# Shifted block with slots innermost, and the masked block written into the same buffer

## The edit

`xnegT` is a view of the same buffer `xneg` with the slot index innermost (stride 4 bytes) and the feature outside (stride 120 bytes). ScalarE's shift writes through it, and the maximum reads through it. The masked block, by VectorE for block 0 and by ScalarE for block 1, is written into it as well instead of back into `xblk[r]`, and the sum reads it there. The buffer's order is now shift, maximum, masked block, sum, for each of the two blocks: a new semaphore `max_done` holds the masked block until the maximum is done, and `neg_used` is given by the sum. In VectorE's list the product and the sum of block 0 stand ahead of `pairs_ahead(1)`.

```diff
--- before.py
+++ after.py
@@ -158,6 +158,7 @@
         erow = hotf[2][0:1, 0:NB]
         erow_i = hotf[3][0:1, 0:NB].bitcast(i32)
         d32 = xneg[:, :, :].rearrange("p k f -> p (k f)")[:, 0:NU * J].bitcast(i32)
+        xnegT = xneg[:, :, :].rearrange("p k f -> p (k f)").rearrange("p (f k) -> p f k", k=K)
         xneg_row = xneg[:, :, :].rearrange("p k f -> p (k f)")
         lim = xneg_row[:, 1600:1602]
         tcnt = xneg_row[:, 1610:1612]
@@ -213,6 +214,7 @@
         blk_used = [sem("blk_used0"), sem("blk_used1")]
         mask_ready, neg_done, own_done, neg_used, feat_ready = sem("mask_ready"), sem("neg_done"), sem("own_done"), sem("neg_used"), sem("feat_ready")
         fchain = sem("fchain")
+        max_done = sem("max_done")
         mchain = sem("mchain")
 
         xa_in, xf_in, stored = sem("xa_in"), sem("xf_in"), sem("stored")
@@ -516,7 +518,7 @@
                         act.wait_ge(neg_used, 2 * n + r)
                 step = -(-K // BITES)
                 for k in range(q * step, min(K, (q + 1) * step)):
-                    last = nc.scalar.activation(xneg[:, k, :], xblk[r][:, k, :], ACT.Identity,
+                    last = nc.scalar.activation(xnegT[:, :, k], xblk[r][:, k, :], ACT.Identity,
                                                 bias=neg[:, r, k:k + 1])
                 if q == BITES - 1:
                     last.then_inc(neg_done, 1)
@@ -526,10 +528,10 @@
                 if q == 0:
                     act.wait_ge(mask_ready, 2 * n + r + 1)
                     act.wait_ge(blk_in[r], 16 * (n + 1))
-                    act.wait_ge(neg_done, 2 * n + r + 1)
+                    act.wait_ge(max_done, 2 * n + r + 1)
                 step = -(-K // BITES)
                 for k in range(q * step, min(K, (q + 1) * step)):
-                    last = nc.scalar.activation(xblk[r][:, k, :], xblk[r][:, k, :], ACT.Copy,
+                    last = nc.scalar.activation(xnegT[:, :, k], xblk[r][:, k, :], ACT.Copy,
                                                 scale=mask[:, r, k:k + 1])
                 if q == BITES - 1:
                     last.then_inc(own_done, 1)
@@ -1050,15 +1052,18 @@
 
             def block_max(n, r):
                 dve.wait_ge(neg_done, 2 * n + r + 1)
-                reduce(part[:, r, 1, :], xneg[:, :, :].rearrange("p k f -> p f k"), AX.X, ALU.max).then_inc(neg_used, 1)
+                reduce(part[:, r, 1, :], xnegT, AX.X, ALU.max).then_inc(max_done, 1)
 
             def block_own(n, r):
+                dve.wait_ge(max_done, 2 * n + r + 1)
                 chain(fchain, n)(
-                    tt(xblk[r][:, :, :], xblk[r][:, :, :], pmask.unsqueeze(2).to_broadcast([P, K, F]), ALU.mult))
+                    tt(xnegT.rearrange("p f k -> p k f"), xblk[r][:, :, :], pmask.unsqueeze(2).to_broadcast([P, K, F]), ALU.mult))
 
             def block_sum(n, r):
                 copy(bnow[:, r:r + 1], tile_of(brow[:, r, :], n + 1))
-                reduce(part[:, r, 0, :], xblk[r][:, :, :].rearrange("p k f -> p f k"), AX.X, ALU.add).then_inc(blk_used[r], 1)
+                reduce(part[:, r, 0, :], xnegT, AX.X, ALU.add).then_inc(neg_used, 1)
+                dve.wait_ge(neg_used, 2 * n + r + 1)
+                dve.sem_inc(blk_used[r], 1)
 
             def features(link, n, t, s, m):
 
@@ -1124,10 +1129,9 @@
 
                 if T:
                     block_max(i - 1, 0)
-                pairs_ahead(1)
-                if T:
                     block_own(i - 1, 0)
                     block_sum(i - 1, 0)
+                pairs_ahead(1)
                 pairs_ahead(2)
                 if E_:
                     stage_out(i - 3)
```

## The computation

```python
out1 = jax.ops.segment_sum(edge_attr, col, num_segments=n)
cnt = jax.ops.segment_sum(jnp.ones((edge_attr.shape[0], 1), edge_attr.dtype), col, num_segments=n)
out2 = jax.ops.segment_max(edge_attr, col, num_segments=n)
out2 = jnp.where(cnt > 0, out2, jnp.zeros_like(out2))
out3 = out1 / jnp.maximum(cnt, 1.0)
h = jnp.concatenate([x, out1, out2, out3, u[batch]], axis=1)
h = jax.nn.relu(h @ W1 + b1) @ W2 + b2
```

## Baseline

| what | value |
|---|---|
| time, median of 3 runs | 2527.6 us (2527.49 to 2527.88) |
| profiled execution: time | 2526.98 us |
| profiled execution: span | 2525.0 us |
| PE busy | 2040.6 us (81%) |
| DVE busy | 2023.5 us (80%) |
| ACT busy | 1701.8 us (67%) |
| POOL busy | 1671.3 us (66%) |
| from one tile to the next (third bite of the first shift, 1499.80 to 1547.63) | 47.8 us |

### One profiled run, no edit

The page is one execution under the profiler, slowest core; times in us unless marked ns, Lnnn a source line. Parts: engine busy times, 40 slices in busy tenths (PEclk is TensorE's granted clock), DMA queues, the critical chain, the costliest instruction groups (busy, mean ns, idle before and its releaser), DMA issues.

```text
span 2525.0 us, 59178 instructions
## 1 busy us (share of the span) xinstructions
PE 2040.6 (81%) x15756; PEld 1928.3 (76%) x15757; DVE 2023.5 (80%) x3115; ACT 1701.8 (67%) x5995; POOL 1671.3 (66%) x1741
## 2 busy tenths in 40 slices
PE   0035988988888888898898888988988988888887
PEld 0025878878878888788888888878878878888887
DVE  8937788888888888887887878888888888888883
ACT  3416777777777777767767767767767777777773
POOL 5767766766767766766666666666667766667720
PEclk9996999999999999999999999999989999999999
DMA  8757544544544444444444444444544544444420
GB/s 155 230 185 213 167 141 134 164 147 138 164 144 145 159 146 152 147 140 154 144 139 146 153 139 141 157 139 137 160 140 141 161 147 142 154 142 148 156 89 10
DMA packets 185620, 373.08 MB, mean 148 GB/s; under 512 B 87292, under 2 KB 120444, under 8 KB 175628
## 3 DMA queue, kind: packets, MB, share of 16 engines
q0 software_dynamic: 92512, 330.35, 41.7%
q1 hardware_dynamic: 85950, 35.58, 5.7%
q10 hardware_dynamic: 7120, 6.71, 0.8%
HBM read 389.48 MB, written 12.85 MB: 159 GB/s over the span
## 4 chain that ended last, share of the span: by engine, by line
DVE 37%; issue 35%; DVEq 15%; PE 8%; POOL 3%; ACT 2%; DMA 1%; POOLq 0%; ACTq 0%
DVE part L1061 10%; DVE xblk L1057 6%; DVEq L1041 4%; DVEq L248 3%; PE acc L675 3%; POOL rows L432 2%; DVEq L1032 2%; DVEq L1033 2%; DVE pv L1041 2%; PE pF L675 2%; PE pB L675 2%; PE pTA L675 1%; DVE lnb L886 1%; DVEq L1036 1%; DVE agg L1033 1%
## 5 line engine op out<-in xcount | busy, mean ns | idle before, releaser
L432 POOL DMA_INDIRECT rows<-hsplit,sidx x1568 | 1490.0, 950 | 679.1 <-issue 441.4
L519 ACT ACTIVATE xneg<-xblk,neg 128x96 f32<-128x96 f32 x2940 | 812.5, 369 | 219.8 <-DVE part L1053 145.7
L675 PE MATMUL acc<-rows,hot 128*128 128x256 f16 x3920 | 577.3, 314 | 322.0 <-DVE agg L1033 269.9
L675 PEld LDWEIGHTS acc<-rows,hot 128*128 x3920 | 489.6, 150 | 390.8 <-issue 340.5
L675 PE MATMUL pB<-h1T,Wih 128*128 128x128 f32 x4704 | 565.4, 280 | 2.8 <-ACT zT L597 2.1
L675 PEld LDWEIGHTS pB<-h1T,Wih 128*128 128x128 f32 x4704 | 554.5, 197 | 5.2 <-issue 3.9
L1053 DVE TENSOR_REDUCE part<-xneg 128x96 f32<-128x2880 f32 x98 | 508.6, 5190 | 35.7 <-ACT xneg L519 16.0
L1061 DVE TENSOR_REDUCE part<-xblk 128x96 f32<-128x2880 f32 x98 | 506.6, 5170 | 0.0
L532 ACT ACTIVATE xblk<-xblk,mask 128x96 f32<-128x96 f32 x1470 | 399.8, 361 | 0.0
L566 ACT ACTIVATE gio<-pB,gb 128x128 f32<-128x128 f32 x588 | 172.3, 364 | 299.3 <-PE pB L675 294.0
L675 PE MATMUL pB<-featT,W1e 96*128 96x128 f32 x2352 | 280.7, 276 | 0.1
(11 more groups left out here) (151 smaller groups left out, 1744.4 us busy)
## 6 DMA issues: line engine op xcount, KB each, us to landing
rows<-hsplit,sidx POOLq DMA_INDIRECT x1568
Wih<-in_x SPq DMA_DIRECT2D x7, 896.0 KB, 8.8
xa<-in_x SPq DMA_DIRECT2D x49, 128.0 KB
xf<-in_x SPq DMA_DIRECT2D x49, 128.0 KB
out<-ob SPq DMA_DIRECT2D x49, 128.0 KB
hsplit<-W ACTq DMA_DIRECT2D x4, 896.0 KB, 7.0
sidx<-in_src SPq DMA_DIRECT2D x196, 4.0 KB
Wih<-in_wih SPq DMA_DIRECT2D x3, 1024.0 KB, 6.3
```

Source lines behind the costliest of these rows:

```text
L432: pool.indirect_dma_start(rows[q % 2][:, j, :], None, hsplit, bass.IndirectOffsetOnAxis(ap=sidx[:, q, j:j + 1], axis=0)).then_inc(rows_in[ ...
L519: last = nc.scalar.activation(xneg[:, k, :], xblk[r][:, k, :], ACT.Identity, bias=neg[:, r, k:k + 1])
L675: return nc.tensor.matmul(o, l, r, start=a, stop=b)
```

## Forecast, written ahead of the run

Taken as the bound: one round laid end to end through the shared buffer, 55.4 us, about 56 with handoffs, 8 over 47.8; over 49 tiles some 400 us more, 2,930. With possible lengthening, 2,985 us, range 2,860 to 3,180.

## Timing with the edit

Run time went up by 28.1%.

The changed kernel takes 3,238.5 us (median of 4 runs, 3,235.3 to 3,240.3) against 2,527.7 us: a ratio of 1.281, 95% interval 1.279 to 1.283. That is 710.7 us more, 14.5 us for each of the 49 tiles.

A forecast was written before the change was run, and what follows sets the result against it.

The forecast's parts named there:

- the product: Block 0's masking product on VectorE: 3.15 us laid out; at the reduction's rate 5.2 us, 100 us in all.
- the second shift up to the last gate: ScalarE's second fill of the shared buffer, through the last gate: 11.1 us of the round.
- the things that might lengthen the round: Product's writes jumping by 120 bytes (100 us in all), ScalarE's writes jumping, an idler TensorE losing clock; forecast 2,985 after 2,930.
- first shift with two bias steps: Start of the round: ScalarE's shift with two interleaved bias steps, 10.1 us.
- maximum, product, sum of block 0: VectorE's three instructions on the first block, 3 x 3.15 us.
- cell product to the second maximum's start: Stretch after the last gate, from the cell product until the second block's maximum starts: 9.9 us.
- second maximum: VectorE's maximum of the second block, which its masking must now wait for: 3.15 us.
- masking of block 1: ScalarE's masking of the second block, starting only after its maximum, with one copy between: 8.6 us.
- sum of block 1: VectorE's sum that ends the round, which the next tile's first shift must wait for: 3.15 us.
- a loss of clock: A TensorE left idle more may also lose clock; no size given.
- ScalarE's strided writes: Risk that ScalarE's writes, which jump too, lengthen the round; no size given.
- The other side: ScalarE's and TensorE's work overlaps the waits, VectorE's reductions set the round: about 2,330 us; chance of faster 0.06.

## Looking back

### Why the prediction was right in direction and too low

**The main cause, shown.** The changed kernel is slower because one buffer holds the shifted block and the masked block of both blocks, so four fills and four reductions of every tile stand in one closed chain across ScalarE and VectorE, together with the work that the engines' lists put between them. With the shifted block in the new layout and VectorE's work in the order of the kernel before, the kernel took 2,338 us with both masked blocks kept out of the buffer and 3,236 us with both in it; sharing block 0 alone cost 383 us and block 1 alone 484. The part of the change that was an improvement, the slots innermost, makes the kernel 7.5% faster than before when the shift and the maximum alone take it and nothing is shared; the sharing takes that and 711 us more. This is what the prediction forecast: slower, because of that chain, with the second block's masking no longer beside other work. The sum was the wrong part: 2,985 us, at most 3,180. Two of its terms were too small, the product and the second shift up to the last gate, and what was added for the things that might lengthen the round, some 55 us, was far from making up for it.

**Term by term.** The prediction laid one round of the changed kernel end to end at 55.4 us, from rows of the kernel before. One round of the changed kernel, 1838.31 to 1899.61, measured:

| stretch | laid out, us | measured, us |
|---|---|---|
| first shift with two bias steps | 10.1 | 10.2 |
| maximum, product, sum of block 0 | 9.45 | 12.2 |
| second shift up to the last gate | 11.1 | 14.6 |
| cell product to the second maximum's start | 9.9 | 9.0 |
| second maximum | 3.15 | 3.3 |
| masking of block 1 | 8.6 | 8.8 |
| sum of block 1 | 3.15 | 3.2 |
| round | 55.4 | 61.3 |

The shown round is 5.9 us longer than laid out: 2.75 in the first block's three instructions, 3.5 in the second shift up to the last gate, and small differences that nearly cancel. One more term was off: the round of the kernel before was taken as 47.8 us from one tile, but from the first to the last product of block 0 (195.0 to 2,454.4 us, 48 rounds) it averages 47.1, and the changed kernel's 61.6. Of the growth, this hid some 0.7 us a tile, 34 us.

**The product was mis-sized.** Block 0's masking product was laid out at 3.15 us, with 5.2 as a thing that might happen. It took 5.60 us, since its writes jump by 120 bytes; with the change kept and the buffer in its old layout, so that the writes go in order, it took 3.15 us. At 2.45 us a tile on the chain this is about 120 us. It would have been the better guess for the sum: in the kernel before, reductions whose reads jump took two thirds longer than the product in order, though no row there showed what jumping writes cost. The Trainium skill, "SBUF — State Buffer", in its note on cachelines under the DMA port swizzle, says that each access which crosses to a new 16-byte line pays a penalty; VectorE's numbers agree, for reads (5.19 against 3.15 us) and writes (5.60 against 3.15), but ScalarE's writes, 120 bytes apart as well, do not (4.46 against 4.36 us for 16 instructions), and there the measurement decides.

**The second shift up to the last gate was mis-sized, by 3.5 us a tile, about 170 us.** Its 11.1 us were copied from the kernel before, where ScalarE waited for nothing in it; now ScalarE waits 3.2 us in it for the third gate group. TensorE gets there late and slowly: it idles 8.4 us until VectorE, busy with the product and the sum, has prepared the next pairs. The granted clock of three stretches of the changed kernel (start and end, length, busy us and instructions of PE, PEld, DVE, ACT and POOL, then the TensorE clock as a share of 2.4 GHz, DMA share, GB/s): the pairs, the third gate group, the last gate group a round earlier.

```profile
1863.80:1867.20 3.40, 3.38 (x16) 2.69 (x17) 1.33 (x3) 3.40 (x14) 0.00 (x0) 0.50 0.00 0
1867.20:1871.20 4.00, 4.00 (x28) 4.00 (x27) 1.21 (x5) 0.89 (x4) 2.38 (x3) 0.69 0.25 72
...
1810.20:1813.00 2.80, 2.80 (x27) 2.80 (x26) 0.00 (x0) 2.77 (x10) 2.17 (x3) 1.00 0.55 165
```

After the idle stretch the pairs run at 0.50, the 1.2 GHz level, and take 3.60 us instead of 1.91; the 24 gate matmuls behind them take 4.03 instead of 2.84. That is 2.9 us more, which by this one round accounts for most of the 3.5; it is an estimate, since no run holds the clock alone. The prediction named a loss of clock and gave it no price. The Trainium skill, "TensorE: Matmul & The Clock Gate", Part 1, gives these two levels, with the lower one for an idle engine; the trace agrees (0.50 behind the 8.4 us). A further 1.1 us of TensorE's idle time follows a new wait of VectorE, which now waits for its own sum before it frees the gathered block: with block 1 masked in its gathered block again and the changed order kept, the gap of 1.09 us stands behind the sum that has this wait and not behind the other. No run takes that wait out, so what it costs stays open. The moved pairs are not to blame for the late gates, though: with the order put back alone the kernel took 3,236 us, because TensorE then idled 8.3 us one step later, behind ScalarE's copy of the sums, and its gate matmuls took 5.14 us there. The idle time belongs to the chain, not to the place of the pairs.

**What held.** The reductions were forecast at 3.15 us with their reads in order, and took that. ScalarE's strided writes, named as a risk, cost next to nothing: 16 instructions took 4.46 us instead of 4.36.

**The other side.** The prediction said that the time would end near 2,330 us if VectorE's shorter reductions set the round. With the slots innermost for the shift and the maximum, and nothing shared, the kernel took 2,338 us. That the numbers agree is chance: the prediction reckoned with half the gain of four shorter reductions a tile, and here two are shorter and nearly all of their 200 us came through, while TensorE, busy 92% in the middle of the run, is the fuller engine.

### What to carry to other kernels

Before a second product is put into a buffer, write down who fills and who empties it round a whole loop, with the work that each engine's list puts in between, and add up that closed chain: it bounds the round even where every engine is a third idle or more. Judge the parts of a change apart; here a layout worth 7.5% was buried under a reuse of memory that cost 900 us. And when a chain makes an engine idle, reckon that what comes after the idle time can run slower than in the profile before.

### What the runs showed of the hardware

In these runs VectorE pays for a jump on the write side much as on the read side (no other strides were run): a product over 2,880 fp32 per partition took 3.15 us with writes in order and 5.60 us with writes 120 bytes apart; a reduction over as many took 3.15 us reading in order and 5.19 us reading 384 bytes apart. ScalarE hides it: one instruction of 96 elements shows 468 ns instead of 369 with writes 120 bytes apart, but 16 in a row took 4.46 us instead of 4.36, since they overlap; the mean of one instruction would have misled here.
